# Splitting Q and K through one full-height tile, with a new order of steps

### Which function is being tuned?

```python
x = L0_attn_inputs                                    # (2, 1024, 128)
x = x + _layernorm(_L0_attn_ref(_layernorm(x), L0_attn_W_qkv, L0_attn_W_out))
x = x + _layernorm(_L0_ffn_ref(_layernorm(x), router_W, router_b, W1, b1, W2, b2))
...
# attention: qkv = inputs @ W_qkv; 16 heads, D = 64
score = jnp.einsum('bihd,bjhd->bijh', q, k) / D ** 0.5
wmat = jax.nn.softmax(score * mask + 1e+30 * (mask - 1.0), axis=2)   # mask: lower triangle
out = jnp.einsum('bijh,bjhd->bihd', wmat, v).reshape(b, l, H * D) @ W_out
...
# experts: top-1 of softmax(x @ router_W + router_b)
h = relu(x @ W1[e] + b1[e]); y = h @ W2[e] + b2[e]; out = gate * y
```

### What was edited?

The high part of a chunk is first copied whole, 128 partitions at once, into a small tile `hi` with two buffers; the two halves go from there to T1 or K1 in two further copies. The low part of the chunk is one difference between the bank and `hi`, into `q_lo` or the new `k_lo`; K's low part reaches K2 by two transfers, where the differences wrote it in place before. The output tile `o_sb` has one buffer in place of two, with a wait on the turning of the outputs before it. The orders of even and odd steps are new.

```diff
-    even = "M0 M1 Q0 M2 Q1 M3 S0 C0 Q2 M4 S1 M5 Q3 S2 M6 S3 M7 S4 M8 S5 O0 S6 M9 S7 S8 M10 S9 M11 O1 B0 R0 S10 S11"
-    odd = "M0 M1 T0 T1 M2 M3 Y0 M4 V0 M5 S0 S1 M6 V1 S2 M7 S3 S4 O0 S5 M8 M9 C0 S6 M10 Y1 S7 S8 M11 O1 S9 R0 S10 B0 S11"
+    even = "C0 M0 Q0 M1 M2 M3 Q1 O0 S0 M4 M5 S1 S2 B0 M6 Q2 S3 M7 S4 M8 S5 M9 Q3 S6 M10 M11 S7 S8 O1 R0 S9 S10 S11"
+    odd = "T0 M0 T1 M1 M2 V0 Y0 M3 S0 C0 S1 M4 M5 S2 B0 V1 M6 S3 S4 S5 M7 M8 S6 O0 S7 M9 Y1 M10 M11 S8 O1 S9 R0 S10 S11"
...
+            hi = sbm("hi", [P, 2, 512], F32R)
             q_lo = sbm("q_lo", [P, L], F32R)
+            k_lo = sbm("k_lo", [P, L], F32R)
...
-            o_sb = sbm("o_sb", [P, 2, IT, P])
+            o_sb = sbm("o_sb", [P, IT, P])
...
+                def k_low_rows(b, s):
+                    o0, o1 = OWN[s]
+                    sp.dma_start(K2[o0:o1, b, s, :].bitcast(F32), k_lo[o0:o1, :].bitcast(F32)).then_inc(s_klo_stacked[s], 16)
...
                     sp.wait_ge(freed["Q"], 4 * u + 2)
                     for s in range(2):
                         q_low_rows(b, s)
+                    sp.wait_ge(s_hi, 4 * u + 2)
                     for s in range(2):
                         q_high_rows(b, s)
...
                     sp.wait_ge(s_hi, 4 * u + 4)
                     for s in range(2):
                         k_rows(b, s)
+                    sp.wait_ge(freed["Q"], 4 * u + 4)
+                    for s in range(2):
+                        k_low_rows(b, s)
...
                 def q_low(u, b, i, bank, n):
-                    dve.wait_ge(s_hi, 4 * u + n + 1)
+                    dve.wait_ge(s_hi_both, 4 * u + n + 1)
                     c = 512 * (i % 2)
-                    for s in range(2):
-                        o0, o1 = OWN[s]
-                        hi = (T1 if i < 2 else K1)[o0:o1, b, s, c:c + 512].bitcast(F32)
-                        dst = q_lo[o0:o1, c:c + 512] if i < 2 else K2[o0:o1, b, s, c:c + 512]
-                        last = dve.tensor_tensor(dst, ps_r[o0:o1, bank, :], hi, ALU.subtract)
-                    last.then_inc(freed["Q"], 1)
+                    dve.tensor_tensor((q_lo if i < 2 else k_lo)[:, c:c + 512], ps_r[:, bank, :], hi[:, n % 2, :].bitcast(F32),
+                                      ALU.subtract).then_inc(freed["Q"], 1)
...
-                def normalise(g, b, s, k, bank):
+                def normalise(g, u, s, k, bank):
+                    if s == 0 and not (isinstance(u, int) and u == 0):
+
+                        dve.wait_ge(full["T"], 2 * (u - 1) + k + 1)
...
                 def q_high(u, b, i, bank, n):
                     act.wait_ge(full["Q"], 4 * u + n + 1)
                     c = 512 * (i % 2)
+                    if n > 1 or not isinstance(u, int) or u > 0:
+
+                        act.wait_ge(freed["Q"], 4 * u + n - 1)
+                    act.activation(hi[:, n % 2, :], ps_r[:, bank, :], ACT.Copy).then_inc(s_hi_both, 1)
+                    act.wait_ge(s_hi_both, 4 * u + n + 1)
                     for s in range(2):
                         o0, o1 = OWN[s]
-                        last = act.activation((T1 if i < 2 else K1)[o0:o1, b, s, c:c + 512], ps_r[o0:o1, bank, :],
+                        last = act.activation((T1 if i < 2 else K1)[o0:o1, b, s, c:c + 512], hi[o0:o1, n % 2, :].bitcast(F32),
                                               ACT.Copy)
                     last.then_inc(s_hi, 1)
...
                 def max_scores(g, u, b, s, n):
                     if n == 0:
+                        if s == 0:
+
+                            pe.wait_ge(s_hi, 4 * u + 4)
                         pe.wait_ge(s_qlo_stacked[s], 16 * u + 16)
                         pe.wait_ge(s_k_stacked[s], 16 * u + 16)
                         if s == 1:
 
                             for t in range(2):
                                 pe.wait_ge(s_qhi_stacked[t], 16 * u + 16)
+                                pe.wait_ge(s_klo_stacked[t], 16 * u + 16)
```

More of the change, by code:

```diff
@@ L171, in build @@
         s_qhi_stacked = [sem(f"s_qhi_stacked{s}") for s in range(2)]
+        s_klo_stacked = [sem(f"s_klo_stacked{s}") for s in range(2)]
+        s_hi_both = sem("s_hi_both")
         s_k_stacked = [sem(f"s_k_stacked{s}") for s in range(2)]
@@ L295, in _ @@
                 q_low_rows(0, 1)
+                sp.wait_ge(s_hi, 4)
                 for s in range(2):
                     q_high_rows(0, s)
+                    k_low_rows(0, s)
                 sp.wait_ge(s_zero, 2)
@@ L462, in normalise @@
                     dve.wait_ge(s_rec, 2 * g + k + 1)
-                    dve.tensor_tensor(o_sb[:, b, 4 * k:4 * k + 4, DH * s:DH * s + DH], four[:, :, 0:DH],
+                    dve.tensor_tensor(o_sb[:, 4 * k:4 * k + 4, DH * s:DH * s + DH], four[:, :, 0:DH],
                                       rec[:, 4 * k:4 * k + 4].unsqueeze(2).to_broadcast([P, 4, DH]),
@@ L497, in body @@
                         if kind == "O":
-                            normalise(g - 1, (r - 1) // 2 % 2, (r - 1) % 2, i, bank)
+                            normalise(g - 1, 2 * p + (r - 1) // 2, (r - 1) % 2, i, bank)
                         if kind == "Q":
-                            if i == 0:
+                            if i % 2 == 0:
                                 for s in range(2):
-                                    dve.wait_ge(s_qlo_stacked[s], 16 * u1)
+                                    dve.wait_ge((s_klo_stacked if i else s_qlo_stacked)[s], 16 * u1)
                             q_low(u1, b1, i, bank, i)
@@ L522, in _ @@
                 for k in range(2):
-                    normalise(4 * NPAIR - 1, 1, 1, k, RING["epi"][(4, "O", k)][0])
+                    normalise(4 * NPAIR - 1, 2 * NPAIR - 1, 1, k, RING["epi"][(4, "O", k)][0])
                 for c in range(2):
@@ L666, in turn_outputs @@
                     for t in range(4):
-                        last = pe.transpose(ps_r[:, bank, P * t:P * t + P], o_sb[:, b, 4 * c + t, :], identf[:])
+                        last = pe.transpose(ps_r[:, bank, P * t:P * t + P], o_sb[:, 4 * c + t, :], identf[:])
                     last.then_inc(full["T"], 1)
```

### Where does the old version spend its time?

How to read it: one execution, slowest core, us unless ns; L and a number is a source line. 1 busy time by engine, 2 the same in 40 slices (tenths; PEclk the granted TensorE clock), 3 DMA queues, 4 the chain that set the end, 5 groups by cost and what they waited for, 6 DMA issues and landing times. The chain is left out here.

```text
span 669.0 us, 17394 instructions
## 1 busy us (share of the span) xinstructions
PE 554.4 (83%) x5898; PEld 452.8 (68%) x5899; DVE 476.8 (71%) x1378; ACT 333.7 (50%) x726; POOL 375.8 (56%) x385
## 2 busy tenths in 40 slices
PE   3789999999999999999999999999999706049890
PEld 1448687787869696867778686968678606048780
DVE  8686879697878778796978787887975494005562
ACT  3353656556565646465565656564645133026450
POOL 4016676766666676767676666667678250712344
PEclk9977999999999999999999999999999865559995
DMA  4451505050523314040505143240400040664430
GB/s 118 94 123 33 108 27 115 11 133 10 114 47 84 81 41 106 25 106 16 130 0 122 34 97 70 52 103 28 96 19 26 1 129 0 253 160 162 155 115 14
DMA packets 36274, 52.83 MB, mean 79 GB/s; under 512 B 4192, under 2 KB 24195, under 8 KB 36240
## 3 DMA queue, kind: packets, MB, share of 16 engines
q1 hardware_dynamic: 34704, 49.21, 29.6%
q0 software_dynamic: 1536, 3.19, 1.3%
HBM read 12.66 MB, written 6.90 MB: 29 GB/s over the span
## 5 line engine op out<-in xcount | busy, mean ns | idle before, releaser
L375 POOL TENSOR_TENSOR probs_lo<-probs 128x1024 f16<-128x1024 f32 (+2 forms) x250 | 279.5, 1150 | 5.3
L559 ACT ACTIVATE probs<-banks 128x512 f32<-128x512 f32 (+3 forms) x384 | 173.5, 490 | 134.9 <-PE banks L641 130.6
L627 PE MATMUL banks<-K,T 128*128 128x512 f32 (+3 forms) x384 | 148.1, 414 | 10.9 <-DVE mx_half L441 10.2
L639 PE MATMUL banks<-T,K 128*128 128x512 f32 (+3 forms) x384 | 146.3, 389 | 1.0 <-DMA T<-ml 1.0
L370 POOL TENSOR_SCALAR_AFFINE_SELECT probs<-probs 128x512 f32<-128x512 f32 x64 | 41.2, 643 | 185.9 <-ACT probs L559 185.9
L641 PE MATMUL banks<-T,K 128*128 128x512 f32 (+3 forms) x384 | 130.2, 348 | 0.0
L441 DVE CUSTOM_DVE_ANT_0 junk<-banks,mask_rows 128x512 bf16<-128x512 f32 (+3 forms) x256 | 120.0, 487 | 13.1 <-PE banks L627 10.8
L656 PE MATMUL banks<-v_hi,probs 128*128 128x65 bf16 x1152 | 113.3, 196 | 2.8 <-DVE probs_lo L516 2.8
L658 PE MATMUL banks<-v_lo,probs 128*128 128x64 f16 x1152 | 112.7, 194 | 0.0
L660 PE MATMUL banks<-v_hi,probs_lo 128*128 128x65 bf16 x1152 | 112.3, 194 | 0.0
L656 PEld LDWEIGHTS banks<-v_hi,probs 128*128 128x128 bf16 x1152 | 105.1, 98 | 10.6 <-issue 6.8
(11 more groups left out here) (133 smaller groups left out, 749.5 us busy)
## 6 DMA issues: line engine op xcount, KB each, us to landing
K<-K SPq DMA_DIRECT2D x32, 256.0 KB, 5.6
T<-q_lo SPq DMA_DIRECT2D x32, 256.0 KB, 3.8
T<-T SPq DMA_DIRECT2D x32, 256.0 KB, 5.0
w_now<-weights SPq DMA_DIRECT2D x24, 322.0 KB, 2.7
xs_rows<-blank SPq DMA_DIRECT2D x8, 390.0 KB, 2.7
W<-in_L_attn_W_qkv_dram SPq DMA_DIRECT2D x16, 192.0 KB, 4.7
weights<-in_L_ffn_W_dram SPq DMA_DIRECT2D x8, 256.0 KB, 2.6
aux<-xs_rows SPq DMA_DIRECT2D x1, 1584.0 KB, 8.0
```

The lines of the kernel that those rows point to most:

```text
L375: pool.tensor_tensor(probs_lo[:, s, part], probs[:, s, part], probs_hi[:, s, part], ALU.subtract).then_inc(s_plo, 1)
L559: act.activation(probs[:, s, OFF[j] + c:OFF[j] + c + w], ps_s[:, n % RING_S, 0:w], ACT.Exp, scale=SCALE).then_inc(s_exp, 1)
L627: pe.matmul(ps_m[:, n % RING_M, 0:w], T1[:, b, s, P * i:P * i + P], K1[:, b, s, c:c + w], start=True, stop=True).then_inc(full["M"], 1)
L639: pe.matmul(ps_s[:, n % RING_S, 0:w], K1[:, b, s, P * j:P * j + P], T1[:, b, s, rows], start=True, stop=False)
```

### How long did it take before?

| | before |
|---|---|
| time, median of 3 runs | 670.6 us |
| profiled execution, its own time | 670.79 us |
| its span | 669.0 us |
| TensorE (PE) busy | 554.4 us, 83% |
| VectorE (DVE) busy | 476.8 us, 71% |
| ScalarE (ACT) busy | 333.7 us, 50% |
| GpSimd (POOL) busy | 375.8 us, 56% |
| granted TensorE clock, mean | 0.931 of full speed |

### What was expected?

The prediction took TensorE to bound the attention loop, busy 59 of 62 us. Its terms, 16 x (2.3 - 1.1 - 0.5), gave 11 us less and a forecast of 659 us, range 645 to 671.

### Did it help?

Faster: a run takes 1.7% less time than it did.

| | before | after |
|---|---|---|
| time, median of 4 runs | 671.07 us (669.99 to 671.79) | 658.4 us (657.02 to 661.22) |
| ratio, with 95% interval | | 0.9826 [0.9805, 0.9847] |
| profiled execution, its own time and span | 670.79, 669.0 us | 661.22, 659.5 us |
| VectorE busy | 476.8 us | 412.8 us |
| ScalarE busy | 333.7 us | 369.5 us |

The change saves 12.7 us. The profiled execution of after is the longest of its four, so its span understates the gain.

The account below looks back on a forecast made before the run.

Parts of the forecast that it names:

- TensorE is the bound, and only its waits count: Attention loop: TensorE busy 59 of 62 us at full clock; removed VectorE work is worth only the TensorE waits it ends.
- An even step loses 2.3 us and gets all but 1.1 back: Even step of 16.2 us against 13.9 of streaming: 2.3 us lost; earlier free bank and new order win back most.
- GpSimd leaves a wait of about 1 us at the first value product: Front of even step: about 6.5 us of TensorE work against GpSimd's 0.64 + 6.18 us and the exponential before it.
- The late K transfer costs an odd step about 0.5 us: Last K chunk late in even step: K lands in an estimated 3.1 us, next maximum 5.2 us away; wait about 0.5 us.
- the way to a slower result: K's transfer still needs 5.6 us: 2.9 us lost in 15 steps, 44 against 20 won, about 694 us; slower 0.22.
- The sum: Attention steps: 16 x (2.3 - 1.1 - 0.5) = 11 us less; prologue, router and expert stages stay.
- an engine with room: ScalarE, busy 36 of 62 us, takes an added full-height copy of about 0.6 us per chunk, 38 us over 64 chunks.

### Why was the prediction right?

The forecast was 659 us, and the kernel took 658.4 (671.07 before; ratio 0.9826, interval 0.9805 to 0.9847).

**The main cause.** The split and the order pay only together. Measured apart, the new split under the old order took 702.95 us and the new order with the old split 683.53, both slower than before; together they took 658.4. The new split frees a PSUM bank after one copy and one difference, about 1.3 us, and the new order puts a value product right behind the first two projections, where that bank is wanted. When each difference was made to wait for all three copies, so that the bank was held as long as before, the full change took 676.31 us, and its even steps grew from 14.65 to 16.19 us; 1.29 us of that growth is the later start of that one value product. When instead VectorE was given one more operation of 0.73 us per chunk, with the bank freed early, the time was 662.58 us; by its busy time that brought back 4.4 of the 7.0 us of load per 60 us that the change had taken away. Under the new order the new split is worth 683.53 - 658.4 = 25 us. Some 18 of them hang on how soon the difference runs and frees the bank, and some 4 to 6 on VectorE's load, which was given back only in part. The order in turn spreads the chunks: from 200 to 320 us of the trace after, no product of TensorE waits for an exponential. With the new split under the old order 1.8 us of each even step went to such waits, while ScalarE, which now makes a third copy of each chunk, ran without a gap with copies ahead of the exponentials.

**TensorE is the bound, and only its waits count: right.** It was busy 59.0 of 62 us and is now 60.6, while VectorE's busy time fell by 64 us for a gain of 12.7.

**An even step loses 2.3 us and gets all but 1.1 back: the difference was nearly right, both terms were too large.** The step went from 16.2 to 14.65 us, 1.55 us won where 1.2 was forecast. The 2.3 us came from an estimate of 13.9 us for the streaming; by the profile, which models the ends of products, TensorE stood idle for 1.44 us of such a step before (0.88 for a difference, 0.56 for a maximum) and for 0.02 us after. So less was lost than forecast, and next to nothing of the 1.1 us stayed as idle time; what makes up the 0.75 us between 13.9 and 14.65 is not shown. That the two errors cancel is luck.

**GpSimd leaves a wait of about 1 us at the first value product: neither the cause nor the cost held.** The trace shows 0.8 us there and names GpSimd, but it is a wait of the weight load only, and the projection ahead covers it: no wait of TensorE's products shows. GpSimd's last subtraction also ended 0.34 us before the difference that frees the bank, and the product began 0.15 us after that difference. The product followed the difference by 0.13 us with the new order and the old split, and by 0.15 us in the full change with the bank held longer, where GpSimd had ended 1.79 us before.

**The late K transfer costs an odd step about 0.5 us: right, a little low.** It cost 0.65 in the steady state: 0.26 us for K, and 0.42 for the rows of the maxima, which the forecast did not have and which queue behind the new transfers of K's low part. In the first odd step of the trace the same two waits took 4.8 us, and the step grew by 3.6. With the last K chunk moved earlier by two score pieces and two maximum pieces, the odd step was back at 14.66 us, and the even one at 15.84, for 667.45 us in all. Landing took 3.8 us at the median, not the estimated 3.1, and not the 5.6 on which the way to a slower result rested. The sum counted 16 steps of each kind, where 15 even steps project; with the measured sizes it gives 15 x (1.55 - 0.65) = 13.5 us, against 11 forecast and 12.7 measured.

**The step that was unsound: ScalarE as "an engine with room".** By its mean, 36 of 62 us, it has room. Under the old order, with the new split, it ran 10.4 us without a gap in the even steps read, TensorE waited 1.45 us for one exponential, and even steps took 17.5 us. Freeing the bank early or late made no difference to their length there: 17.49 us both ways at the full clock, with 1.0 us of the wait moved from the exponentials to the bank. The forecast credited the bank and did not ask what the copies would do to the exponentials. It escaped this only because the order came with the split, which is luck too.

The Trainium skill, PSUM — Partial Sum Buffer, section "Engine vs sequencer instructions", calls the queues of ScalarE, VectorE and GpSimd "strict FIFO". The traces agree: with two K chunks close together, VectorE stood idle for 1.02 us at a difference that waited for ScalarE, until 259.38 us, while the next maximum in its queue, whose product had ended at 258.56, came only after it.

### What carries over to other kernels?

A faster hand-over of a buffer and a new order of work can each be a loss and together a gain, so try them as a pair, and ask of each order which buffer its next product wants first. Judge the room on an engine in the stretch where the work lands, not by its mean. Where a wait on several semaphores is put down to one engine, compare the end of every candidate with the start of what waited, and see whether the products stood idle or only the weight load.

### What did the runs show of the hardware that was not expected?

The low clock made a bad order worse. The new split under the old order took 702.95 us, the same with its banks held longer 692.88, although their even steps agree at 17.49 us where the granted clock is full. In the first, nine even steps took 18.9 to 20.4 us, in sum 16 us above 17.49 each, against 3 us in the second; in one of them the mean granted clock was 0.91, and TensorE had stood idle there for 0.70, 0.35 and 1.45 us within 4 us. The kernel with the banks held longer stood idle for 0.97, 0.70 and 0.78 us in an even step, about as much in sum, and its clock fell in two. In both kernels the even steps at the full clock show the same idle times as those in which the clock fell, to 0.2 us each. Why it fell more often in the one than in the other stays open.

ScalarE's copy of 64 x 512 from SBUF takes 630 ns; the one from PSUM took 593 before. The Trainium skill, VectorE: DVE Perf Modes, section "The TRN2 errata — SBUF-src ops pay a fixed extra latency per instruction", gives ScalarE 52 cycles more at 1.2 GHz for an SBUF source, an estimate of 43 ns; the traces show 37 ns.
